# One-hots of one scalar, states in a ring of four steps, and a partner mask in a graph network's softmax aggregation

### What does this kernel compute?

```python
msg = relu(x[src] + edge_attr) + EPS
m = segment_max(msg, dst)            # per node and channel; 0 where a node has no edge
e = exp(msg - m[dst])
alpha = e / segment_sum(e, dst)[dst]
agg = segment_sum(alpha * msg, dst)
out = agg + x
h = relu(layer_norm(out @ W1.T + b1, g1, be1)) @ W2.T + b2
return layernorm(x + h)              # over the 64 channels
```

### Which lines change?

The one-hots of the columns have one scalar, the column, and hold 0 or 1. The weight moves to the one-hots of the rows on ScalarE: their activation of |row - edge's row| gets a small offset that depends on the edge, so that its ReLU comes out as the weight. The state tiles and the quotients lie in a ring of four steps behind one another, so that a step finds its predecessor's end in place, and only every fourth step copies it to the front; some waits count further back. ScalarE takes the snapshot, one step later. The mask of equal nodes in front of `hold` gives way to a third mask, "the next node is this one's partner in a pair", which is made ahead of the loop and spread by one more matmul of TensorE into the PSUM bank where VectorE multiplies it with the quotients in place. Pairs of nodes without edges point to a row of zeros in the table, and the node stage drops its multiplication by the mask. Some buffers share memory.

The core of the diff:

```diff
-    NO_ROW = 2 * 2 * HALF
+    ZERO_ROW = 2 * 2 * HALF
+    NO_ROW = ZERO_ROW + 2
+    MASKS = 6
...
+        def now(slot):
+            return slice(slot * GROUP + 1, slot * GROUP + GROUP + 1)
+        def late(slot):
+            return slice(slot * GROUP, slot * GROUP + GROUP)
+        def end_of(slot):
+            return slice((slot + RE - 1) % RE * GROUP + GROUP, (slot + RE - 1) % RE * GROUP + GROUP + 1)
...
+            then(v.tensor_tensor(step_rows[:, :, :], rawf[:, 1], rawf[:, 2], ALU.subtract), last=False)
+            then(v.tensor_scalar(odd_rows[:, :, :], raw[:, 1], 1, None, ALU.bitwise_and))
+            v.scalar_tensor_tensor(same_rows[:, 2], step_rows[:, :, :], 1.0, odd_rows[:, :, :],
+                                   ALU.is_equal, ALU.mult).then_inc(masks_made, 1)
...
-            then(v.tensor_scalar(minus_p[:, :, :], int_a[:, :, :], -1.0, None, ALU.mult))
+            then(v.tensor_scalar(minus_p[:, :, :], int_a[:, :, :], -1.0, 0.125, ALU.mult, ALU.add))
...
-            then(v.tensor_scalar(edge_w[:, :, :], int_a[:, :, :], 0.25, 0.25, ALU.mult, ALU.add))
-            then(v.tensor_tensor(edge_w[:, :, :], edge_w[:, :, :], new_node[:, :, :], ALU.mult))
-            then(v.tensor_scalar(edge_w[:, :, :], edge_w[:, :, :], 1.0, None, ALU.add))
+            then(v.scalar_tensor_tensor(edge_w[:, :, :], int_a[:, :, :], 1.0, new_node[:, :, :], ALU.add, ALU.mult))
+            then(v.scalar_tensor_tensor(minus_p[:, :, :], edge_w[:, :, :], -0.0625, minus_p[:, :, :], ALU.mult, ALU.add))
...
-                v.tensor_scalar(pair_row[:, :, :], upto[:, :, :], -1.0, 0.0, ALU.add, ALU.max).then_inc(p_dve, 1)
+                v.scalar_tensor_tensor(upto[:, :, :], upto[:, :, :], float(-1 - ZERO_ROW), some[:, :, :],
+                                       ALU.add, ALU.mult).then_inc(mid_made, 1)
+                dve.wait_ge(mid_made, 3)
+                v.tensor_scalar(pair_row[:, :, :], upto[:, :, :], float(ZERO_ROW), None, ALU.add).then_inc(p_dve, 1)
...
-                    wait(dve, carried, s.j)
-                    wait(dve, drop_made, s.j - 1)
-                    wait(dve, snapped, s.j - 1)
-                    v.tensor_tensor_scan(state[:, s.slot % 2, 0, 1:], same_bc[:, s.slot, :], msg_ps[:, s.slot % 2, :],
-                                         state[:, s.slot % 2, 0, 0:1], ALU.mult, ALU.max).then_inc(maxed, 1)
+                    wait(dve, drop_made, s.j - 2)
+                    wait(dve, snapped, s.j - RE + 1)
+                    v.tensor_tensor_scan(state[:, 0, now(s.slot)], same_bc[:, s.slot, :], msg_ps[:, s.slot % 2, :],
+                                         state[:, 0, 0:1] if s.known and s.j == 0 else state[:, 0, end_of(s.slot)],
+                                         ALU.mult, ALU.max).then_inc(maxed, 1)
...
-                if s and not (s.known and s.j == NI - 1):
+                if s and s.slot == RE - 1 and not (s.known and s.j == NI - 1):
                     dve.wait_ge(maxed, s.j + 1)
-                    wait(dve, drop_made, s.j)
-                    v.tensor_copy(state[:, 1 - s.slot % 2, 0, 0:1], state[:, s.slot % 2, 0, GROUP:GROUP + 1]).then_inc(carried, 1)
+                    v.tensor_copy(state[:, 0, 0:1], state[:, 0, RE * GROUP:]).then_inc(carried, 1)
                 if s:
                     dve.wait_ge(maxed, s.j + 1)
                     wait(dve, e_made, s.j - 1)
-                    v.scalar_tensor_tensor(below[:, s.slot % 2, :], msg_ps[:, s.slot % 2, :], 0.0, state[:, s.slot % 2, 0, 1:],
+                    v.scalar_tensor_tensor(below[:, s.slot % 2, :], msg_ps[:, s.slot % 2, :], 0.0, state[:, 0, now(s.slot)],
                                            ALU.max, ALU.subtract).then_inc(below_made, 1)
...
                 if q:
                     dve.wait_ge(inv_made, q.j + 1)
+                    wait(dve, turned_back, q.j - RE + 1)
+                    v.tensor_tensor(quot[:, now(q.slot)], state[:, 2, now(q.slot)], log_d[:, q.slot % 2, :],
+                                    ALU.mult).then_inc(divided, 1)
+                    dve.wait_ge(partner_spread, q.j + 1)
+                    dve.wait_ge(divided, q.j + 1)
+                    if q.slot == 0:
+                        wait(dve, quot_carried, q.turn)
+                    v.tensor_tensor(back_ps[:, 0, :], back_ps[:, 0, :], quot[:, late(q.slot)], ALU.mult).then_inc(starts_made, 1)
+                    if q.slot == RE - 1 and not (q.known and q.j == NI - 1):
+                        v.tensor_copy(quot[:, 0:1], quot[:, RE * GROUP:]).then_inc(quot_carried, 1)
+                    first_hold = q.known and q.j == 0
                     wait(dve, turned_back, q.j - 1)
-                    v.tensor_tensor(quot[:, q.slot % 2, 1:], state[:, q.slot % 2, 2, 1:], log_d[:, q.slot % 2, :],
-                                    ALU.mult).then_inc(divided, 1)
-                    dve.wait_ge(divided, q.j + 1)
-                    wait(dve, quot_carried, q.j)
-                    wait(dve, rows_made, q.j)
-                    v.scalar_tensor_tensor(back_ps[:, 0, :], same_bc[:, q.slot, :], 0.0, quot[:, q.slot % 2, 0:GROUP],
-                                           ALU.is_equal, ALU.mult).then_inc(starts_made, 1)
-                    if not (q.known and q.j == NI - 1):
-                        v.tensor_copy(quot[:, 1 - q.slot % 2, 0:1], quot[:, q.slot % 2, GROUP:GROUP + 1]).then_inc(quot_carried, 1)
-                    first_hold = q.known and q.j == 0
                     dve.wait_ge(starts_made, q.j + 1)
                     if not first_hold:
                         dve.wait_ge(held, q.j)
                     v.tensor_tensor_scan(hold[:, q.slot % 2, :], same_bc[:, q.slot, :], back_ps[:, 0, :],
                                          0.0 if first_hold else hold[:, 1 - q.slot % 2, GROUP - 1:GROUP],
                                          ALU.mult, ALU.add).then_inc(held, 1)
-                if r:
-                    dve.wait_ge(a_made, r.j + 1)
-                    dve.wait_ge(d_made, r.j + 1)
-                    v.tensor_copy(snap[C:P, bass.ds(r.j, 1), :].rearrange("p a q -> p (a q)"),
-                                  state[C:P, r.slot % 2, :, bass.ds(column + 1, 1)].rearrange("p q a -> p (q a)")).then_inc(snapped, 1)
...
                             ins = v.tensor_scalar(hot_c[:, h.slot % 2, 2 * k + half, :], col_ids[:, :],
-                                                  dst_c[:, bass.ds(h.j * G + k, 1), half],
-                                                  edge_w[:, bass.ds(h.j * G + k, 1), half], ALU.is_equal, ALU.mult)
+                                                  dst_c[:, bass.ds(h.j * G + k, 1), half], None, ALU.is_equal)
                     ins.then_inc(hot_c_made, 1)
...
-                    v.tensor_tensor(agg[:, s.slot % 4], agg[:, s.slot % 4],
-                                    has[:, bass.ds(s.j, 1), :, :].rearrange("p b q (k a) -> p (b q k) a", a=1).broadcast_to(
-                                        (P, G, C)), ALU.mult).then_inc(agg_cut, 1)
-                    dve.wait_ge(agg_cut, s.j + 1)
...
                 if q:
+                    wait(pe, rows_made, q.j)
+                    pe.sem_inc(back_open, 1)
+                    t.matmul(back_ps[:, 0, :], pick[:, 2, :], masks[:, bass.ds(q.j * GROUP, GROUP)],
+                             start=True, stop=True).then_inc(partner_spread, 1)
                     pe.wait_ge(divided, q.j + 1)
-                    wait(pe, rows_made, q.j)
                     for k in range(G):
-                        t.transpose(back_ps[:, 1, k * P:(k + 1) * P], quot[:, q.slot % 2, 1 + k * P:1 + (k + 1) * P], ident[:, :])
+                        t.transpose(back_ps[:, 1, k * P:(k + 1) * P], quot[:, now(q.slot)][:, k * P:(k + 1) * P], ident[:, :])
...
                 q = slot.step(-2)
+                if q:
+                    act.wait_ge(a_made, q.j + 1)
+                    a.activation(snap[C:P, bass.ds(q.j, 1), :].rearrange("p a q -> p (a q)"),
+                                 state[C:P, :, bass.ds(column + (q.slot * GROUP + 1), 1)].rearrange("p q a -> p (q a)"),
+                                 ACT.Copy).then_inc(snapped, 1)
...
-                    a.activation(hot_p[:, h.slot % 2], off_p[:, :, :], ACT.Relu, scale=-1.0,
-                                 bias=one_col[:, 0:1]).then_inc(hot_p_made, 1)
+                    a.activation(hot_p[:, h.slot % 2], off_p[:, :, :], ACT.Relu, scale=-4.0,
+                                 bias=most_col[:, 0:1]).then_inc(hot_p_made, 1)
```

More of the change, by code:

```diff
@@ L144, in gnn_resnorm @@
         dst_c = sb("dst_c", [P, TILES, 2])
-        same_rows = sb("same_rows", [P, 2, 4, P], BF16)
-        masks = sb("masks", [4, HALF], BF16)
-        pick = sb("pick", [4, 2, P], BF16)
+        col_of = sb("col_of", [P, TILES, 2])
+        same_rows = sb("same_rows", [P, 3, 4, P], BF16)
+        odd_rows = sb("odd_rows", [P, 4, P], I32)
+        masks = sb("masks", [MASKS, HALF], BF16)
+        pick = sb("pick", [MASKS, 3, P], BF16)
```

(60 more changed lines are left out.)

51 lines of the change are left out of this document (28 added, 23 removed).

### What did one profiled run look like?

How to read it: one execution, slowest core, us unless ns; L and a number is a source line. 1 busy time by engine, 2 the same in 40 slices (tenths; PEclk the granted TensorE clock), 3 DMA queues, 4 the chain that set the end, 5 groups by cost and what they waited for, 6 DMA issues and landing times.

```text
span 942.8 us, 15139 instructions
## 1 busy us (share of the span) xinstructions
PE 715.5 (76%) x2965; PEld 434.4 (46%) x2965; DVE 860.3 (91%) x1860; ACT 702.5 (75%) x1521; POOL 586.5 (62%) x601
## 2 busy tenths in 40 slices
PE   1466676677676677667775652999999999999996
PEld 1233343334332333334333321666666666666664
DVE  4899999999999999999999881899999999999997
ACT  0576776667676776767766520999999999999997
POOL 7777777777777777777777004755555555555540
PEclk9977767766768766866668755999999999999998
DMA  6234334433344444433443223333333333333331
GB/s 98 49 78 96 93 91 102 115 91 92 93 110 107 92 96 119 94 91 91 114 104 78 59 58 89 96 110 110 114 109 111 108 113 112 109 109 114 108 98 49
DMA packets 156760, 91.20 MB, mean 97 GB/s; under 512 B 70915, under 2 KB 147324, under 8 KB 156732
## 3 DMA queue, kind: packets, MB, share of 16 engines
q1 hardware_dynamic: 131464, 64.33, 24.1%
q0 software_dynamic: 18880, 25.73, 13.4%
q10 hardware_dynamic: 6392, 0.90, 0.7%
HBM read 52.21 MB, written 38.69 MB: 96 GB/s over the span
## 4 chain that ended last, share of the span: by engine, by line
DVE 29%; ACT 26%; issue 26%; PE 13%; DVEq 3%; DMA 2%; ACTq 1%; SPq 0%; POOL 0%; POOLq 0%
ACT sq L1058 6%; DVE state L704 6%; ACT h_n L1040 6%; ACT inv L1051 6%; DVE hot_c L754 5%; ACT z_sq L1045 3%; DVE hold L729 3%; DVE quot L715 3%; PE psum L891 3%; DVE below L698 3%; PE psum L884 3%; ACT o_t L1063 2%; PE psum L935 2%; PE psum L906 2%; DVE state L670 2%
## 5 line engine op out<-in xcount | busy, mean ns | idle before, releaser
L467 POOL DMA_INDIRECT x_src<-in_x_dram,src_idx x368 | 372.3, 1012 | 112.1 <-issue 111.5
L489 POOL DMA_INDIRECT agg<-seg_rows,pair_row x196 | 185.7, 947 | 156.7 <-DVE o_sum L802 111.5
L1024 ACT ACTIVATE off_p<-node_ids,minus_p 128x128 bf16<-128x128 bf16 x392 | 119.2, 389 | 23.8 <-DVE mid_cnt L574 23.8
L866 PE MATMUL psum<-state,ident 128*128 128x512 f32 x98 | 86.2, 977 | 55.4 <-DVE state L670 55.4
L935 PE MATMUL psum<-sq,mean_w 128*128 128x512 f32 x196 | 110.8, 647 | 10.8 <-ACT sq L1058 4.7
L927 PE MATMUL psum<-w_t,h_n 128*128 128x64 f32 x784 | 108.3, 281 | 1.7 <-ACT h_n L1040 1.7
L754 DVE TENSOR_SCALAR hot_c<-col_ids,dst_c,edge_w 128x196 bf16<-128x196 bf16 x392 | 106.1, 361 | 1.4 <-issue 1.4
L994 ACT ACTIVATE psum<-psum 128x512 f32<-128x512 f32 x49 | 28.5, 582 | 104.7 <-PE psum L870 104.7
L943 PE MATMUL psum<-o_t,w_t 128*128 128x256 f32 x392 | 101.6, 382 | 0.5 <-ACT o_t L1063 0.5
L927 PEld LDWEIGHTS psum<-w_t,h_n 128*128 128x128 f32 x784 | 94.9, 191 | 13.5 <-ACT h_n L1040 1.9
L1015 ACT ACTIVATE row_out<-psum,eps_col 128x1024 f32<-128x1024 f32 x49 | 54.6, 1114 | 61.8 <-PE psum L884 61.8
(11 more groups left out here) (167 smaller groups left out, 1464.2 us busy)
## 6 DMA issues: line engine op xcount, KB each, us to landing
seg_rows<-row_out SPq DMA_DIRECT2D x98, 256.0 KB, 2.9
x_src<-in_x_dram SPq DMA_DIRECT2D x97, 128.0 KB, 2.1
out_dram<-row_out SPq DMA_DIRECT2D x97, 128.0 KB, 1.8
e_sum<-in_edge_attr_dram SPq DMA_DIRECT2D x91, 128.0 KB, 2.5
x_src<-in_x_dram,src_idx POOLq DMA_INDIRECT x368, 2.5
agg<-seg_rows,pair_row POOLq DMA_INDIRECT x196, 2.5
e_sum<-in_edge_attr_dram ACTq DMA_DIRECT2D x6, 128.0 KB, 4.7
x_src<-in_x_dram,src_slot POOLq DMA_INDIRECT x24, 4.0
```

What stands on the lines that cost most here:

```text
L467: nc.gpsimd.indirect_dma_start(out=x_src[:, slot, k, half, :], out_offset=None, in_=x, in_offset=bass.IndirectOffsetOnAxis(ap=which, axis= ...
L489: nc.gpsimd.indirect_dma_start(out=agg[:, j % 4, 2 * q:2 * q + 2, :].rearrange("p k c -> p (k c)"), out_offset=None, in_=seg_rows[0:NO_ROW ...
L1024: ins = a.activation(off_p[:, 2 * k + half, :], node_ids[:, :], ACT.Abs, bias=minus_p[:, bass.ds(h.j * G + k, 1), half])
```

### How fast was the old version?

| what | value |
|---|---|
| time, median of 3 runs | 943.86 us (942.38 to 944.12) |
| the profiled execution's own time, and its span | 945.72 us, 942.8 us |
| VectorE (DVE) busy in the span | 860.3 us (91%) |
| TensorE (PE) busy, and its weight loads (PEld) | 715.5 us (76%), 434.4 us (46%) |
| ScalarE (ACT) busy | 702.5 us (75%) |
| GpSimd (POOL) busy | 586.5 us (62%) |
| mean granted TensorE clock, share of full | 0.82 |

### What happened to the run time?

Change in run time: +1.6%.

The changed kernel takes 959.54 us on the median (955.7 to 961.8), against 943.99 us for the kernel before in the same comparison: a ratio of 1.0158 with a 95% interval of 1.0114 to 1.0202. It is slower, by some 16 us. Its profiled execution has a span of 959.5 us, against 942.8 us.

A forecast was written before the change was run, and what follows sets the result against it. In the edge stage it took TensorE's lower-clock transposes, then GpSimd's gathers, as limits: about 10.2 us per step. 944 - 13 (edge loop) - 1 (node stage) + 1 (third mask) = 931 us, range 918 to 943.

The forecast's parts named there:

- TensorE's added partner matmul may cost a little of it: Edge stage, TensorE's step: the added matmul may take a little of the 13 us gain; no size given.
- 944 - 13 - 1 + 1: Whole kernel: 944 us before, 13 less in the edge loop, 1 less in the node stage, 1 more ahead of the loop.
- The one-hots: Edge stage, VectorE: eight one-hots, 2.18 us a step, lose about 1.2 us if they run above one element per cycle.
- the second half of the argument: Edge stage: shorter one-hots do not shorten a step in which TensorE is at the lower clock; the scan already awaited its transposes.
- GpSimd as the limit behind: Edge stage: eight gathers at 0.94 + 0.30 us take about 10.0 us, against about 10.5 us per step before.
- 10.2 us a step: Edge stage: expected step time, 0.3 us less than before, in some 45 steps: 13 us.
- faster one-hots that collide with the gathers: Edge stage rival: GpSimd needs 0.4 us more per step, 10.6 us, giving about 948 us; slower was given 0.13.
- The node stage: Node stage: removed masking frees VectorE, which does not set the pace there; gain 0 to 2 us.
- The time ahead of the loop: Ahead of the edge loop: making the third mask adds 1 to 2 us.
- The copies at the ends of the state tiles and quotients: Edge stage, VectorE: two carry copies removed in three steps of four; no separate size given.

### Why was the prediction wrong?

The forecast was 931 us, a gain of 13 us, and the kernel became slower, 959.54 against 943.99 us.

**The main cause is the place of the new partner matmul in TensorE's queue: it stands behind the drop matmuls, and VectorE needs it in every step between its quotient and its hold scan.** (The partner matmul spreads the new mask over the partitions; the drop matmuls, three in a step, form the difference of neighbouring running maxima and have to wait for VectorE's maximum scan.) The changed kernel with the partner matmul moved ahead of the drop matmuls, and nothing else altered, took 935.75 us instead of 959.54 us. With the mask of equal nodes put back and no partner matmul at all it took 929.66 us; with a matmul of the same size but zero weights behind the drop matmuls, for which VectorE does not wait, 928.91 us; and with one wait of VectorE for that zero matmul added, 961.75 us. So it is the wait, not TensorE's work.

**The step that failed: "TensorE's added partner matmul may cost a little of it."** The sum, 944 - 13 - 1 + 1, has no term for it: it was put at nothing, and the matmul, 0.4 to 0.6 us long, was not followed to its place. The step's loop runs from VectorE's maximum scan to its hold scan, and from there over TensorE's transposes of the hold scan's result, its counts and its transposes of the edge sums back to the next maximum scan. Before the change VectorE did not need the drop matmuls until the next step: its two state scans, the quotient and the masking ran beside them. The partner matmul, queued behind them, ties the hold scan of the same step to their end. In one step of the changed kernel the quotient was ready at 308.72 us, and the partner matmul, whose inputs had been there since 302.35 us, ended only in time for VectorE to go on at 309.42 us. The old kernel's trace held what was needed: in one of its steps the last drop matmul ended at 305.34 us and the masking began at 305.69 us, so a further matmul of 0.6 us behind the drop had no room.

**The cost was larger than the wait.** The wait took VectorE 9.0 us in 400 of the changed kernel, some 0.25 us a step. Between the runs with and without the wait for the zero matmul the stretch from maximum scan to hold scan, which holds the wait, grew by 0.29 us a step, but that from hold scan to the next maximum scan, in which neither work nor order differ, by 0.51 us. There TensorE sets the pace, and the granted clock over 400 us fell from 0.75 to 0.68. Three stretches of the run without the wait (hold scan to maximum scan, maximum scan to hold scan, hold scan to maximum scan), then two of the changed kernel (maximum scan to hold scan, hold scan to maximum scan); PEclk is the granted clock:

```profile
core 0: us, PE busy (x) PEld busy (x) DVE busy (x) ACT busy (x) POOL busy (x), PEclk, DMA share, GB/s
302.70:307.35 4.65, 3.31 (x17) 2.82 (x17) 3.30 (x10) 2.50 (x7) 3.43 (x5) 0.50 0.11 21
307.35:313.65 6.30, 5.46 (x11) 1.72 (x10) 6.17 (x9) 3.28 (x8) 4.77 (x6) 0.55 0.63 152
313.65:316.97 3.32, 2.18 (x19) 1.61 (x17) 3.31 (x10) 3.24 (x7) 2.62 (x3) 1.00 0.13 27
```

```profile
303.30:310.21 6.91, 6.07 (x11) 2.01 (x10) 6.17 (x9) 4.22 (x10) 5.28 (x6) 0.50 0.58 142
310.21:314.86 4.65, 3.53 (x19) 2.83 (x17) 3.30 (x11) 3.41 (x8) 3.54 (x4) 0.50 0.11 22
```

At full clock the stretch from hold scan to maximum scan takes 3.2 to 3.3 us, at half clock 4.65 us. Without the wait the two alternated from step to step: of 43 steps between 60 and 500 us, 21 had drop matmuls at half clock and this stretch behind them at full clock, and 20 had it the other way round. With the wait no stretch was shorter than 3.7 us, 32 of the loop's 45 took 4.4 us or more, and in 25 of 40 steps between 60 and 500 us drop matmuls that lay mostly at half clock were followed by a stretch of 3.7 us or more as well. The Trainium skill, page "TensorE: Matmul & The Clock Gate", Part 1, says that "the default state is throttled, and activity releases the throttle". The traces agree with it only in so far as the same matmuls in longer steps got the lower mean clock: a stretch with TensorE busy for 5.46 of 6.30 us was followed by the full clock, and one with 6.07 of 6.91 us by the half. Why the full clock came back in time without the wait and not with it is not settled by any run.

**The one-hots: right in direction, too large.** The forecast took 1.2 us a step for possible if they ran at more than one element per cycle, and held that TensorE's transposes would eat part of it. The eight went from 2.18 to 1.53 us, 0.65 us. Alone in the kernel before they brought it to 937.75 us, a gain of 6 to 7 us or 0.14 us a step, and the next scan's wait for TensorE rose from 4.6 to 19.6 us in 400. So the second half of the argument, that shorter one-hots are largely lost while the step waits for TensorE, held.

**GpSimd as the limit behind: its pace was met, but that it is the limit was not shown.** The forecast's 10.2 us a step rests on eight gathers at 0.94 + 0.30 us, some 9.9 us. Without the wait for the partner matmul steps took 10.2 us. GpSimd's gathers from 100 to 500 us, in the kernel before, the changed one, and the one with the zero matmul and no wait:

```profile
L467 POOL DMA_INDIRECT x_src<-in_x_dram,src_idx x305 | 307.6, 1008 | 92.9 <-issue 92.6 <-DVE e_sum L747 0.3
L495 POOL DMA_INDIRECT x_src<-in_x_dram,src_idx x304 | 294.3, 968 | 106.3 <-issue 89.4 <-DVE e_sum L776 16.9
L496 POOL DMA_INDIRECT x_src<-in_x_dram,src_idx x314 | 305.7, 973 | 95.8 <-issue 95.8
```

In the first and the last GpSimd goes from gather to gather with gaps of 0.3 us alone, and VectorE's edge sums in the last do not wait for gathers either (0.0 us idle ahead of them), so which of the two sets the pace of 10.2 us is open. That the kernel without the partner matmul took 929.66 us, next to the forecast's 931 us, is therefore partly luck: the one-hots gave half of what was taken for possible, and the limit it was computed from is not shown. In the changed kernel, with 11.0 us a step, GpSimd waited 16.9 us of 400 for VectorE's edge sums. The rival that the forecast named, faster one-hots that collide with the gathers, did not come: a gather took 1008 ns before, 968 ns in the changed kernel and 1004 ns with the faster one-hots alone.

**The node stage: right.** From its first sum to the end it took 360.1 us before and 360.2 us after, although VectorE lost 98 multiplications of 415 ns. One of VectorE's groups there, before and after (some buffers have new names), and the copy that picks from the snapshots at the end of the edge stage of the changed kernel:

```profile
L789 DVE SCALAR_TENSOR_TENSOR h_n<-psum,b_c,inv 128x512 f32<-128x512 f32 x98 | 73.5, 750 | 11.0 <-ACT inv L1053 5.5
```

```profile
L817 DVE SCALAR_TENSOR_TENSOR e_msg<-psum,b_c,e_exp 128x512 f32<-128x512 f32 x98 | 73.6, 751 | 51.7 <-ACT e_exp L1087 51.2 <-issue 0.5
...
L745 DVE COPY mrg<-snap 128x3 f32 x1 | 0.2, 170 | 2.7 <-ACT snap L1038 2.7
```

The freed 41 us became waiting: VectorE's idle time ahead of this operation rose from 11.0 to 51.7 us, nearly all of it for ScalarE, which was busy for 292.53 of 300 us there already before. The last row shows what the forecast did not see: the snapshot, moved behind ScalarE's copy of the rows, is late once, in the last step. VectorE stands 2.7 us for it; before, it stood 1.3 us at this point for the copy of the rows, so the snapshot accounts for some 1.4 of the 2.4 us by which the way from the edge loop to the node stage grew. The time ahead of the loop, expected 1 to 2 us longer for the third mask, became 1.3 us shorter; no run shows why.

**The rest of the change.** The copies at the ends of the state tiles and quotients, which the forecast listed as removed, were nearly free: the stretch from maximum scan to hold scan, in which they stand, took 6.26 us before and 6.26 us in the changed kernel with the old mask, where three of four are gone. In the old trace a copy of 0.14 us began at 306.37 us, before the masking ended at 306.46 us, and the hold scan began at 306.49 us. Without the partner matmul the changed kernel took 929.66 us, with the one-hots alone the kernel before took 937.75 us; these 8 us belong to the rest of the change, the two intervals barely overlap, and no run says to which part of it. Placed early, the partner matmul cost some 6 us of them again (935.75 us), with up to 0.1 us a step more in each of the two stretches; why is open.

### What carries over to other kernels?

A new instruction on an in-order engine can cost not its duration but the wait of whoever needs it: look at what stands ahead of it in its queue, and put it where its inputs are ready and the engine would stand anyway. Here the same matmul cost 24 us behind the drop matmuls against a place some 5 us earlier in the step. And where a step alternates between two engines, a wait on one of them can also cost clock on the other, so the loss may be more than the idle time that the profile shows for the wait.

### What did the runs show of the hardware that was not expected?

- A wait on VectorE changed TensorE's granted clock, with TensorE's work in a step unaltered: 0.75 without it, 0.68 with it, over the same 400 us of the edge stage.
- A second scalar, with the operation that uses it, makes a one-hot of 128x196 bf16 slower, also when it is the constant 1.0 read from memory: 351 ns against 278 ns on the mean in the changed kernel, 362 ns with the weights before. At 0.96 GHz, which the Trainium skill gives in "VectorE: DVE Perf Modes", section "Specifications", 196 elements are 204 ns at one per cycle and 102 ns at two, an estimate; the 73 to 84 ns that were saved are nearer to that step than to the one down to four per cycle (153 ns), which the same page's section "What auto-detection actually checks" would lead one to hope for. As only this one size was run, a fixed cost of the second scalar would look the same.
